# Two attention passes and a routed feed-forward: the first pass's outputs transposed into place on chip

### Which function is being tuned?

```
x   = x + xattn(layernorm(x), ctx)          # pass 0: for each b, over s
src = layernorm(x)
x1  = ln(src + attention(src))              # pass 1: for each s, over b
probs    = softmax(x1 @ gate_w.T + gate_b)  # top 2 of 8 experts per token
moe      = sum over the two: share * (relu(x1 @ w1[e].T + b1[e]) @ w2[e].T + b2[e])
out = x + ln(x1 + moe)
```

### What does the change do?

Pass 0 gains, for each tile, a transpose on TensorE of its normalised output and a copy by ScalarE into the places where pass 1 wants the columns, in the spare half of `x_all`; pass 1's input transposes and copies are gone, and its products read `x_all` directly. The rows still go to `src_all` by DMA, for the residual. The bias products are spread over the last steps of pass 0 and the first of pass 1. The route of the last four tiles moves into the experts' first steps, with the scatters rearranged to match; the drain of pass 1 is six steps shorter and has fewer warming products; SP loads the first three expert tiles ahead of four other copies, and spreads the blank rows. In the combination `scale_and_add` goes ahead of `shift`.

```diff
-            for n in range(-6, NT + (15 if phase else 6)):
+            for n in range(-6, NT + (9 if phase else 8)):
...
-            return (ps_s, ps_pt)[e // 2 % 2][:, F * (e % 2):F * (e % 2 + 1)]
+            return (ps_s[:, 0:F], ps_s[:, F:2 * F], ps_in[:, :])[e % 3]
...
-                    if p < NT - 2:
-                        hand_over(sp, p, 1)
+                    hand_over(sp, p, 1)
...
+            for p in range(NT - 4):
+                second_copy(p)
...
+            for p in range(3):
+                load_tile(p)
+            for p in range(NT - 4, NT):
+                second_copy(p)
...
-                if phase == 1 and so_far(k - 6, phase) > NT:
-                    act.wait_ge(att["tok_done"], so_far(k - 6, phase) - NT)
+                if so_far(k - 6, phase):
+                    act.wait_ge(att["tok_done"], so_far(k - 6, phase))
...
                 p = k - 7
+                if phase == 0 and live(p, phase):
+                    nc.scalar.activation(x_all[:, :, 1, 0:D].rearrange("p n (c w b) -> p w b c n", c=2, b=2)[:, p, :, :, :],
+                                         ps_y[:, P:2 * P].rearrange("p (b c n) -> p b c n", b=2, c=2), ACT.Copy).then_inc(att["tok_ready"], 1)
...
                 p = k + 3
-                if live(p, phase):
+                if phase == 0 and live(p, phase):
...
                     nc.scalar.activation(xt[:, p % 2, :], ps_y[:, 2 * P:3 * P], ACT.Copy).then_inc(att["in_ready"], 1)
...
-                    if p == NT - 1:
-                        for n in (p - 1, p):
-                            act.wait_ge(att["y_ready"], n + 1)
-                            hand_over(act, n, 1)
...
+                    if p == NT:
+                        for n in range(4):
+                            pool.wait_ge(handed[n], 2 * 16 * NT // 4)
...
+                if phase == 1 and T1 < q < T1 + 3:
+                    for n in (2 * q - T1 - 2, 2 * q - T1 - 1):
+                        for c in range(TOP):
+                            scatter(n, c)
...
-            for n in range(10):
+            for n in range(6):
                 scatter(*next(later))
...
-                if phase == 0 and k in (NT + 2, NT + 3):
-                    add_b1([k - NT - 2])
+                if phase == 0 and NT <= k < NT + 3:
+                    add_b1([k - NT])
+                if phase == 0 and k == NT + 3:
+                    add_b1([3, 4])
+                if phase == 0 and k == NT + 4:
+                    add_b1([5])
+                if phase == 1 and k == NT - 2:
+                    add_b1([6, 7])
...
-            add_b1(range(2, N_EXP))
...
-                if 0 <= k < 17:
-                    plan(False, k)
-                if k == 17:
+                if k in (-2, -1):
+                    for n in range(6):
+                        route_choice(k + 2, n, NT - 4)
+                if k == 1:
+                    route_rows(NT - 4)
+                if k in (2, 3, 4):
+                    for n in range(2):
+                        route_slots(2 * (k - 2) + n, NT - 4)
+                if 2 <= k < 19:
+                    plan(False, k - 2)
+                if k == 19:
...
+                if g >= 2:
+                    scale_and_add(g - 2)
                 if g >= 1:
                     shift(g - 1)
-                if g >= 2:
-                    scale_and_add(g - 2)
...
                 p = k + 3
-                if live(p, phase):
...
-                    nc.tensor.transpose(ps_y[:, 2 * P:3 * P], a, ident[:, :]).then_inc(att["in_done"], 1)
+                if phase == 0 and live(p, phase):
+                    pe.wait_ge(att["xn_ready"], p + 1)
+                    nc.tensor.transpose(ps_y[:, 2 * P:3 * P], xn[:, p % 2, :], ident[:, :]).then_inc(att["in_done"], 1)
...
+                    if p == NT:
+                        pe.wait_ge(att["tok_ready"], NT)
+                    qt = x_all[:, p - NT, 1, 0:D] if phase else xt[:, p % 2, :]
+                    ct = qt if phase else ctx_in[:, p % 4, :]
...
                 p = k - 7
-                if phase == 1 and live(p, phase):
+                if live(p, phase):
                     pe.wait_ge(att["y_ready"], p + 1)
-                    nc.tensor.transpose(ps_y[:, P:2 * P], x_all[:, p - NT, 0, 0:D], ident[:, :]).then_inc(att["tok_done"], 1)
+                    a = x_all[:, p - NT, 0, 0:D] if phase else res[:, p % 4, 1, :]
+                    nc.tensor.transpose(ps_y[:, P:2 * P], a, ident[:, :]).then_inc(att["tok_done"], 1)
...
-                if phase == 1 and k % 4 == 1 and 0 <= q < NT:
...
+                if phase == 1 and k % 4 == 1 and 0 <= q < NT - 4:
+                    ranks_of(q)
...
-                if -3 <= k - phase * NT <= 0:
+                if (-2 if phase else -3) <= k - phase * NT <= (-1 if phase else 0):
                     keep_warm(ps_o if phase else ps_pt, 3)
-                if 2 * NT <= k < 2 * NT + 12:
+                if 2 * NT <= k < 2 * NT + 7:
...
-                    keep_warm(ps_in, 3)
+                    keep_warm(ps_in, 2)
...
-                if phase == 0 and k in (NT + 1, NT + 2):
-                    shift_b1(range(2 * (k - NT) - 2, 2 * (k - NT)))
-                if phase == 0 and k in (NT - 1, NT):
-                    keep_warm(ps_y, 3)
+                if phase == 0 and NT - 1 <= k < NT + 2:
+                    shift_b1([k - NT + 1])
+                if phase == 0 and k == NT + 2:
+                    shift_b1([3, 4, 5])
+                if phase == 1 and k == NT - 2:
+                    shift_b1([6, 7])
...
-            shift_b1(range(4, N_EXP))
...
-            keep_warm(ps_s, 8)
...
+                if k == 1:
+                    ranks_of(NT - 4)
```

More of the change, by code:

```diff
@@ L322, in _, with second_copy @@
             s_v = scratch.rearrange("(i c r) d -> c i r d", i=B, c=2)
-            for p in range(NT):
+            def second_copy(p):
                 sp.wait_ge(att["y_ready"], NT + p + 1)
@@ L337, in load_rows, with blank @@
                 row.update((p + n, value) for n, value in enumerate(values))
[L339 to L343, removed]
+            last = []
+            def blank(e):
+                if e == 0:
+                    sp.wait_ge(moe["tiles_known"], 2)
+                    last.extend(load_values(mybir.EngineType.SP, ends, 0, N_EXP, N_EXP * REGION, row_range))
+                sp.dma_start(packed[bass.ds(last[e], P), :], zero_tile[:, :]).then_inc(blanked, 16)
             sp.wait_ge(moe["tiles_known"], 1)
@@ L348, in _, with load_tile @@
                 sp.wait_ge(packed_out[n], 2 * 16 * 4)
+            def load_tile(p):
+                if p >= 4:
+                    sp.wait_ge(moe["xt_done"], p - 3)
+                    sp.wait_ge(moe["place_ready"], p - 3)
+                sp.dma_start(xs[:, p % 4, :], packed[bass.ds(row[p], P), :]).then_inc(xs_in[p % 4], 16)
             def expert_step(k):
                 p = k + 3
-                if 0 <= p < NM:
-                    if p == N1 - 6:
-                        rows_blank()
+                if 3 <= p < NM:
                     if p == N1:
@@ L364, in expert_step @@
                         sp.dma_start(x_all[c * 64:c * 64 + 64, 8 * n:8 * n + 8, 0, 0:D], s_v[c, :, 8 * n:8 * n + 8, :]).then_inc(x1_read[n], 16)
[L365 to L368, removed]
+                    load_tile(p)
+                    if N1 - 9 <= p < N1 - 9 + N_EXP:
+                        blank(p - N1 + 9)
+            for p in range(3):
+                load_tile(p)
+            for p in range(NT - 4, NT):
+                second_copy(p)
             run_tiles(NM, 2, 3, expert_step)
@@ L413, in step @@
                 if so_far(k + 4, phase):
-                    act.wait_ge(att["in_done"], so_far(k + 4, phase))
+                    act.wait_ge(att["in_done"], min(so_far(k + 4, phase), NT))
                 if so_far(k - 2, phase):
                     act.wait_ge(att["ot_done"], so_far(k - 2, phase))
-                if phase == 1 and so_far(k - 6, phase) > NT:
-                    act.wait_ge(att["tok_done"], so_far(k - 6, phase) - NT)
+                if so_far(k - 6, phase):
+                    act.wait_ge(att["tok_done"], so_far(k - 6, phase))
                 p = k - 3
@@ L455, in step @@
                     act.wait_ge(att["y_shift"], p // 2 + 1)
+                    if phase == 0 and p >= 4:
+                        act.wait_ge(att["tok_done"], p - 3)
                     z = x_all[:, p - NT, 0, 0:D] if phase else res[:, p % 4, 1, :]
                     nc.scalar.activation(z, res[:, p % 4, 0, :], ACT.Identity, bias=rs[:, 2:3], scale=rs[:, 1:2]).then_inc(att["y_ready"], 1)
-                    if p == NT - 1:
-                        for n in (p - 1, p):
-                            act.wait_ge(att["y_ready"], n + 1)
-                            hand_over(act, n, 1)
                 p = k + 2
@@ L580, in step @@
                         pool.wait_ge(row_ready, 1)
-                    pool.wait_ge(att["in_done"] if phase else att["xn_ready"], p + 1)
```

(55 more changed lines are left out.)

### What does the profiler show before the change?

The page is one execution under the profiler, slowest core; times in us unless marked ns, Lnnn a source line. Parts: engine busy times, 40 slices in busy tenths (PEclk is TensorE's granted clock), DMA queues, the critical chain, the costliest instruction groups (busy, mean ns, idle before and its releaser), DMA issues.

```text
span 602.6 us, 18387 instructions
## 1 busy us (share of the span) xinstructions
PE 507.7 (84%) x6124; PEld 422.5 (70%) x6124; DVE 491.7 (82%) x1408; ACT 388.9 (65%) x881; POOL 344.5 (57%) x479
## 2 busy tenths in 40 slices
PE   8999999999977999999999968999899999991000
PEld 7677777777755777777777757888798888991000
DVE  3799899888863888899999875998788898996773
ACT  3789898989733788888888732444344444442972
POOL 3488888889840032447867787576633344443441
PEclk9999999999998999999999988999989999997555
DMA  5602422333220000011111112222412622214452
GB/s 164 186 20 78 115 81 81 89 82 92 75 70 19 2 7 16 16 33 42 43 45 38 42 45 59 63 80 75 108 47 73 156 80 63 59 53 136 117 129 55
DMA packets 58267, 42.69 MB, mean 71 GB/s; under 512 B 7504, under 2 KB 52688, under 8 KB 58176
## 3 DMA queue, kind: packets, MB, share of 16 engines
q1 hardware_dynamic: 53148, 32.31, 19.9%
q0 software_dynamic: 4320, 8.89, 4.6%
q10 hardware_dynamic: 708, 0.30, 0.2%
HBM read 23.22 MB, written 14.07 MB: 62 GB/s over the span
## 4 chain that ended last, share of the span: by engine, by line
PE 44%; POOL 19%; ACT 10%; issue 8%; DMA 8%; DVE 7%; SPq 2%; ACTq 1%; POOLq 0%; DVEq 0%
POOL prob L603 7%; PE ps_s L1083 6%; PE ps_pt L1178 6%; ACT prob L442 4%; PE ps_pt L1265 4%; DMA results<-probt,xs_place 3%; PE ps_s L1255 2%; PE ps_o L1281 2%; PE ps_y L1281 2%; POOL w_split L573 2%; PE ps_s L1256 2%; PE ps_s L1257 2%; PE ps_o L1161 2%; PE ps_o L1280 2%; PE ps_y L1280 2%
## 5 line engine op out<-in xcount | busy, mean ns | idle before, releaser
L622 POOL DMA_INDIRECT results<-probt,xs_place x71 | 69.0, 972 | 82.4 <-DVE probt L985 71.5
L1178 PE MATMUL ps_pt<-shapes,prob 128*128 128x128 f32 x512 | 78.5, 277 | 9.0 <-ACT prob L442 6.8
L541 POOL DMA_INDIRECT packed<-x_all,slot_u x64 | 62.9, 983 | 34.7 <-issue 14.1
L500 ACT ACTIVATE h_hi<-ps_pt 128x512 fp32r<-128x512 f32 x71 | 42.5, 599 | 52.4 <-PE ps_pt L1265 52.4
L1161 PE MATMUL ps_o<-vb,probt 128*64 128x18 f32 x2048 | 71.3, 213 | 2.2 <-ACT probt L410 0.8
L442 ACT ACTIVATE prob<-prob 128x1024 f32<-128x1024 f32 x64 | 67.9, 1062 | 8.0 <-POOL prob L603 7.9
L603 POOL TENSOR_TENSOR prob<-prob,neg_max 128x1024 f32<-128x1024 f32 x32 | 60.9, 1903 | 20.6 <-DVE neg_max L904 20.6
L1083 PE MATMUL ps_s<-kx,q_sb 64*64 64x256 f32 x1024 | 70.1, 389 | 1.1 <-DVE prob L907 1.1
L1161 PEld LDWEIGHTS ps_o<-vb,probt 128*64 128x64 f32 x2048 | 65.0, 138 | 8.3 <-ACT probt L410 3.4
L410 ACT ACTIVATE probt<-ps_pt 128x1024 f32<-128x1024 f32 x64 | 65.5, 1024 | 8.1 <-PE ps_pt L1178 6.7
L1178 PEld LDWEIGHTS ps_pt<-shapes,prob 128*128 128x128 f32 x512 | 58.0, 141 | 15.7 <-ACT prob L442 15.1
(11 more groups left out here) (180 smaller groups left out, 1348.1 us busy)
## 6 DMA issues: line engine op xcount, KB each, us to landing
xs<-packed SPq DMA_DIRECT2D x71, 64.5 KB
w_given<-in_expert_w SPq DMA_DIRECT2D x32, 128.0 KB, 2.7
ctx_in<-in_ctx SPq DMA_DIRECT2D x32, 64.0 KB, 3.0
b_wide<-in_b SPq DMA_DIRECT2D x32, 64.0 KB, 3.3
scratch<-res SPq DMA_DIRECT2D x32, 64.0 KB, 2.5
x_all<-x_all SPq DMA_DIRECT2D x32, 64.0 KB, 1.8
x_all<-scratch SPq DMA_DIRECT2D x8, 256.0 KB, 4.0
prob<-results SPq DMA_DIRECT2D x8, 256.0 KB, 3.4
```

The costliest lines, as they stand in the source:

```text
L541: nc.gpsimd.indirect_dma_start(out=packed, out_offset=bass.IndirectOffsetOnAxis(ap=slot_u[:, c, q:q + 1], axis=0), in_=x_all[:, q, c, :], ...
L622: nc.gpsimd.indirect_dma_start(out=results, out_offset=bass.IndirectOffsetOnAxis(ap=xs_place[:, p % 4, :], axis=0), in_=y_sb[:, p % 4, :], ...
L1178: m = nc.tensor.transpose(ps_pt[:, h * P:(h + 1) * P], prob[:, p % 2, 2 * h:2 * h + 2, :], ident[:, :])
```

### How long did it take before?

| | |
|---|---|
| time, median of 3 | 604.57 us (604.37 to 606.2) |
| the profiled execution: time / span | 604.37 / 602.6 us |
| pass 0, 40 to 100 us: busy PE / DVE / ACT / POOL | 56.70 / 53.66 / 53.84 / 53.11 of 60 us |
| pass 0, 40 to 150 us: one copy from PSUM to `xt`, 128x128 | 278 ns |
| between the passes, 180 to 185 us: busy PE / DVE / ACT / POOL | 1.71 / 0.98 / 0.56 / 0.69 of 5 us |
| pass 1, 200 to 260 us: busy PE / DVE / ACT / POOL | 58.78 / 52.45 / 50.29 / 15.82 of 60 us |
| ahead of the experts, 355 to 360 us | 1.84 / 3.15 / 1.12 / 4.67 of 5 us |
| experts, 440 to 540 us | 98.00 / 89.67 / 46.18 / 41.34 of 100 us |
| combination, 560 to 580 us | 0.00 / 15.10 / 18.21 / 8.97 of 20 us |

### What did the forecast say?

The prediction saw no single bound, each stage being a chain through several engines. Its terms summed as 604.6 - 5 - 3 + 3 - 7 - 4.5 = 588 us, with a range of 579 to 597 us.

### What happened to the run time?

The edit hardly moved the run time (-0.38%).

The change takes 604.21 us (median of 20 runs) against 606.3 us for the kernel before: a ratio of 0.9962, 95% interval 0.9943 to 0.998. It is faster by 0.4%, about 2 us, where 16 us were forecast and 579 to 597 us were the range. The chip of the experiments gave the change 0.997 (0.9943 to 0.9998).

The account below looks back on a forecast made before the run.

Parts of the forecast that it names:

- The boundary between the passes: -5 us forecast: Between the passes, the second pass's first key projection starts near 179.5 us instead of 184.69: 5 us off.
- the bias products would fill waits that remain: Around the boundary between the passes, the moved bias products run in remaining waits; no separate cost was given.
- one such round: After the last tile's normalisation at 178.2 us: one transpose and one ScalarE copy, about 1.2 us, before the second pass's projection.
- Pass 0: +3 forecast: In the first pass each tile gains a transpose and a scattered ScalarE copy, charged 0.1 us per tile, 3 us.
- the engines wait on each other in a ring: In the first pass ScalarE has about 0.45 us per tile unused, as have other engines, but they wait on each other.
- Pass 1: -3 forecast: In the second pass, on TensorE alone, the input transpose costs 0.11 us per tile; removing 32 gives 3 us.
- Before and among the first experts: -7 forecast: Before the experts, 3.98 us of warming products and 4.5 us of choosing experts leave that place: 7 us off.
- The combination: -4.5 forecast: In the combination VectorE's scaling runs during GpSimd's power; six groups give back some 0.75 us each: 4.5 us off.
- the 1 us that the prediction feared: First pass, strongest slower case: scattered copy's 4-byte writes cost 1 us more each, pass grows 32 us, end near 617 us.

### Why was the prediction wrong?

**The boundary between the passes: -5 us forecast, +7.9 us measured. This is the step that failed.** The prediction said that the bias products would fill waits that remain, and that the second pass would start about 1.2 us behind the last normalisation. It priced neither what the moved additions wait for nor the drain's order. The main cause of the outcome is the wait that the first bias addition brought to the end of pass 0. It asks for all pieces of the bias, and SP issues the last behind transfers that depend on that very drain; VectorE stood 5.4 us, the other engines ran dry with it (from 175 to 180 us TensorE was busy 1.47 of 5 us, GpSimd not at all), and TensorE worked at half clock for most of the 20 us behind the hole. With the bias read early and nothing else altered, the kernel took 599.5 us, 0.985 of before against 0.996 for the change, about 7 us less; with products and additions in their old places it took 599.3 us. The share of the half clock in these 7 us was not tried by itself. The Trainium skill's page "DMA: Bandwidth & Descriptors", section "Rules for kernel authors", advises issuing a transfer early and waiting on its semaphore late; these runs agree, the same bytes issued earlier being worth 7 us.

The forecast 5 us are not there even without the wait. With the bias read early the stretch between the two passes' exponentials is 27.8 us, 1 us shorter than before, but up to the fourth exponential of pass 1, where the +7.9 is taken, it is 44.3 us, 2.1 us longer than before. The saved hand-over and input transposes are real: from the end of the last normalisation to the second pass's first key projection it took 2.5 us there (189.57 to 192.05), against 6.5 us before (178.18 to 184.69). But that normalisation ends 13.2 us behind the last exponential instead of 11.2: the last four tiles are normalised, transposed and copied one after another at 1.2 us each, behind nine bias products, where the prediction counted one such round. And the second pass starts more slowly: six more bias products stand ahead of its first scores, and TensorE was granted 0.50 of its clock from 205 to 210 us, 1.00 before. These parts are read from the traces alone.

**Pass 0: +3 forecast, +6.0 measured.** It was right that the engines wait on each other in a ring, but the prediction priced the copy and not its order. The new transpose stands on TensorE behind a key projection that can wait for DMA, and ScalarE's copies and exponential stand behind the transpose: ScalarE waited 8.9 us for it in 20 steps between 40 and 150 us. With the transpose ahead of the projection a step took 4.78 us instead of 4.9 to 5.0, and the kernel 3.9 us less than the change. Another part of the +6 goes with a fall of TensorE's clock between 70 and 80 us, which the kernel before does not have: the two steps there took 12.6 us against 9.95 before, 2.6 us more. Its cause stays open; TensorE was busy 3.76 of the 5 us ahead of it, and 3.91 in the kernel before, where the clock stayed full.

**Pass 1: -3 forecast, -3.5 measured.** One transpose of 0.11 us less per tile on TensorE, which sets the pace there; 32 of them are 3.5 us, which the prediction took as 3.

**Before and among the first experts: -7 forecast, -5.8 and then +6.7 measured.** This step failed too. The drain is shorter, nearly as forecast, but an earlier first tile was taken for an earlier end. GpSimd issues a scatter every 1.26 us, token scatters and results alike, and four more token scatters than before stand ahead of the first result, which went out only at 395.2 us, 5.6 us after it was ready. VectorE and TensorE stood 3.5 us for it. Around this wait two tiles took 5.5 us longer than before, part of it at a granted clock of 0.77 (400 to 405 us), and the first three tiles, with the choice of experts among them, 1.6 us longer. That is read from the trace; no run altered the scatters.

**The later experts: nothing forecast, -4.4 measured.** Before, SP issued eight blank rows in one go, 4.25 us, ahead of a tile that TensorE then waited for; the change issues one per tile. The prediction did not price it. This too is read from the traces alone.

**The combination: -4.5 forecast, -7.7 measured, 7.0 of it by the order.** The mechanism held and its size was off: the scaling now runs under GpSimd's power, and a group takes 3.83 us instead of 4.86, so it gains 1.03 us and not 0.75. With the order put back alone the combination, from ScalarE's first scaling of results to the end, is as long as before, 48.6 us against 41.7 in the change, and the kernel took 612.8 us, 1.006 of before against 0.997 for the change run again, or 5.7 us more.

Of the 16 us by which the forecast missed in the two traces, 13 arose at the boundary, and some 7 of those come from the one wait. Another 8 arose before and among the first experts and 3 in pass 0; the combination and the later experts gave back 8 us more than forecast. That the end is only 16 us off is in part luck, since misses of both signs cancel.

### What carries over to other kernels?

A piece of work that is moved into a wait brings its own waits along: list each semaphore that it waits on, and ask whether the transfer behind it is issued by a queue that itself waits for the stage being filled. Give a constant that is needed in a drain to the queue long before the drain, and let each use wait only for the part that it reads (only the early transfer was tried here). Where an in-order engine gets a new instruction, its place counts as much as its duration: put it ahead of instructions that wait for DMA if another engine's chain hangs on it.

### What did the runs show of the hardware?

- TensorE's granted clock fell behind the hole of 175 to 180 us, in which TensorE was busy 1.47 of 5 us, and stood at 0.54 and 0.50 in the next two slices although it was busy 4.2 and 4.4 us of 5 in them; the same bias product took 0.43 us apart there and 0.23 us at full clock in the run with the bias read early. 0.50 is the lower of its two levels, 1.2 of 2.4 GHz. The Trainium skill's page "TensorE: Matmul & The Clock Gate", section "HAM oscillation — how this bites in real kernels", describes a kernel whose TensorE falls to half clock at each wait for a DMA and starts cold behind it; this trace agrees, with VectorE's 5.42 us wait for a DMA and 0.54 granted behind it.
- ScalarE's 128x128 copy with 4-byte writes 1,032 bytes apart took 408 ns, against 277 ns for a plain one of that size in the same stretch of the same trace: 0.13 us dearer, not the 1 us that the prediction feared.
- GpSimd's indirect scatters start 1.26 us apart when they queue (393.94 and 395.20): the six token scatters from 387.58 us on hold the first result back by 7.6 us.
